# Weights of a mixture of 1x1 convolutions: one SBUF tensor per expert, moved off a common multiple of 512 bytes

**Profile.** How to read it: one execution, slowest core, us unless ns; L and a number is a source line. 1 busy time by engine, 2 the same in 40 slices (tenths; PEclk the granted TensorE clock), 3 DMA queues, 4 the chain that set the end, 5 groups by cost and what they waited for, 6 DMA issues and landing times.

```text
span 2456.9 us, 27415 instructions
## 1 busy us (share of the span) xinstructions
PE 2443.2 (99%) x11368; PEld 2012.2 (82%) x11368; DVE 1372.8 (56%) x2637; ACT 462.6 (19%) x735; POOL 53.3 (2%) x36
## 2 busy tenths in 40 slices
PE   8999999999999999999999999999999999999999
PEld 6888888888888888888888888888888888888887
DVE  8755546455554656546555464555546465465443
ACT  3211111111211121111111121112111211111111
POOL 0000000000000000000000000000000000000000
PEclk9999999999999999999999999999999999999999
DMA  5222022211222113121220223112221131212210
GB/s 185 90 85 100 28 90 83 102 67 51 75 85 92 67 51 119 41 92 67 86 98 27 91 80 105 67 51 71 89 92 67 51 115 45 92 67 67 78 47 26
DMA packets 127516, 189.55 MB, mean 77 GB/s; under 512 B 16032, under 2 KB 80800, under 8 KB 127392
## 3 DMA queue, kind: packets, MB, share of 16 engines
q1 hardware_dynamic: 127392, 187.80, 22.3%
HBM read 146.03 MB, written 41.75 MB: 76 GB/s over the span
## 4 chain that ended last, share of the span: by engine, by line
PE 98%; DVE 1%; DMA 1%; ACT 0%; issue 0%; POOL 0%; SPq 0%; DVEq 0%; POOLq 0%
PE y_ps L473 16%; PE y_ps L474 16%; PE y_ps L475 16%; PE z_ps L454 16%; PE z_ps L455 16%; PE z_ps L456 16%; PE g_ps L313 1%; PE z_ps L431 0%; DMA rows<-rows_dram 0%; DMA x_raw<-in_x 0%; DMA rows_dram<-wrow 0%; PE z_ps L894 0%; POOL rstd L280 0%; DVE res L530 0%; DVE h_lo L512 0%
## 5 line engine op out<-in xcount | busy, mean ns | idle before, releaser
L501 DVE SCALAR_TENSOR_TENSOR hid<-z_ps,b_sb,rows 128x512 f32<-128x512 f32 x583 | 435.9, 748 | 871.7 <-PE z_ps L456 745.7
L508 ACT ACTIVATE h_hi<-hid 128x512 fp32r<-128x512 f32 x588 | 369.7, 631 | 1737.2 <-DVE hid L501 1731.7
L473 PE MATMUL y_ps<-h_lo,w_hi 128*128 128x512 f32 x1764 | 686.5, 389 | 0.6 <-DVE h_lo L512 0.6
L475 PE MATMUL y_ps<-h_hi,w_hi 128*128 128x512 f32 x1764 | 686.2, 389 | 0.0
L474 PE MATMUL y_ps<-h_hi,w_lo 128*128 128x512 f32 x1764 | 686.2, 389 | 0.0
L454 PE MATMUL z_ps<-x_lo,w_hi 128*128 128x512 f32 x1737 | 677.7, 390 | 0.0
L455 PE MATMUL z_ps<-x_hi,w_lo 128*128 128x512 f32 x1737 | 676.2, 389 | 0.0
L456 PE MATMUL z_ps<-x_hi,w_hi 128*128 128x512 f32 x1737 | 675.8, 389 | 0.0
L512 DVE SCALAR_TENSOR_TENSOR h_lo<-hid,h_hi 128x512 fp32r<-128x512 f32 x588 | 400.9, 682 | 2.9 <-ACT h_hi L508 2.7
L473 PEld LDWEIGHTS y_ps<-h_lo,w_hi 128*128 128x128 f32 x1764 | 331.1, 188 | 70.4 <-DVE h_lo L512 1.0
L475 PEld LDWEIGHTS y_ps<-h_hi,w_hi 128*128 128x128 f32 x1764 | 331.1, 188 | 68.9
(11 more groups left out here) (102 smaller groups left out, 322.8 us busy)
## 6 DMA issues: line engine op xcount, KB each, us to landing
rows<-rows_dram SPq DMA_DIRECT2D x48, 1280.0 KB, 8.1
x_raw<-in_x SPq DMA_DIRECT2D x62, 588.0 KB, 6.0
res<-in_x SPq DMA_DIRECT2D x18, 768.0 KB, 5.6
out<-res SPq DMA_DIRECT2D x17, 768.0 KB, 4.3
rows_dram<-w_in SPq DMA_DIRECT2D x30, 98.0 KB
w_in<-in_w SPq DMA_DIRECT2D x3, 576.0 KB, 10.6
res<-in_x SPq DMA_DIRECT2D x2, 744.0 KB, 6.6
out<-res SPq DMA_DIRECT2D x2, 744.0 KB, 4.0
```

Source lines behind the costliest of these rows:

```text
L473: nc.tensor.matmul(y, w2_hi[:, e, k, ms], h_lo[:, slot], start=first, stop=False)
L475: ins = nc.tensor.matmul(y, w2_hi[:, e, k, ms], h_hi[:, slot], start=False, stop=last)
L501: nc.vector.scalar_tensor_tensor(hid[:, q % HIDS], z_ps[:, q % ZB], b1_sb[:, e, k:k + 1], coef, ALU.add, ALU.mult).then_inc(scaled, 1)
L508: nc.scalar.activation(h_hi[:, q % RING], hid[:, q % HIDS], ACT.Relu).then_inc(hhi_ready, 1)
```

**Timings so far.**

| What | Value |
|---|---|
| median of 3 runs | 2458.89 us |
| profiled execution, span | 2456.9 us |
| PE busy | 2443.2 us, 99% of the span, 11368 instructions |
| PEld (weight loads) busy | 2012.2 us, 82% |
| VectorE busy | 1372.8 us, 56% |
| ScalarE busy | 462.6 us, 19% |
| mean granted TensorE clock | 1.000, its upper level of 2.4 GHz |
| chain that ended last | PE 98%, DVE 1%, DMA 1% |

**Reference program.**

```python
v = groupnorm(x, 32 groups)
top_v, top_i = top_k(softmax(v_pixels @ gate_w + gate_b), 2)
wmap = softmax(top_v)                                   # two weights of a pixel
present = (top_i[:, :, None] == arange(4)).any(0)       # (rank, expert), over all pixels
coef = einsum('ke,kbhw->ebhw', present, wmap)
hdn = relu(einsum('bchw,edc->ebdhw', v, w1) + b1)
y = einsum('ebdhw,eod->ebohw', hdn, w2) + b2
out = x + einsum('ebohw,ebhw->bohw', y, coef)
```

**Change tried.** The four weight tensors (all experts in each) become one tensor for each expert that holds its four matrices one behind the other. The expert's tensors are padded by 32, 32, 64 and 0 bytes, and the first one's content starts 16 bytes in. Two small tensors of 256 bytes, `stT` and `st`, are placed ahead of and behind the rows of h. Modulo 512 bytes, the weights of experts 0 to 3 then start 16, 32, 64 and 128 bytes behind the rows of x, and the rows of h start 256 bytes behind those of x. Instructions, their order and their waits are the same.

```diff
         x_hi = sb("x_hi", [P, 2, NJ, T], f32r)
         x_lo = sb("x_lo", [P, 2, NJ, T], f32r)
+        stT = sb("stT", [P, 2, GROUPS_PER_32, 4])
         h_hi = sb("h_hi", [P, RING, T], f32r)
         h_lo = sb("h_lo", [P, RING, T], f32r)
-        w1_hi = sb("w1_hi", [P, E, NJ, HID], f32r)
-        w1_lo = sb("w1_lo", [P, E, NJ, HID], f32r)
-        w2_hi = sb("w2_hi", [P, E, NK, C], f32r)
-        w2_lo = sb("w2_lo", [P, E, NK, C], f32r)
+        st = sb("st", [P, 2, 32])
+
+        w1_hi, w1_lo, w2_hi, w2_lo = [], [], [], []
+        for e, skew in enumerate((8, 8, 16, 0)):
+            w_of = sb(f"w_of{e}", [P, 4 * NJ * HID + skew], f32r)
+            for i, part in enumerate((w1_hi, w1_lo, w2_hi, w2_lo)):
+                at = i * NJ * HID + (4 if e == 0 else 0)
+                part.append(w_of[:, at:at + NJ * HID].rearrange("p (j d) -> p j d", j=NJ))
...
-                    nc.tensor.matmul(z, w1_hi[:, e, j, ks], lo, start=(j == 0), stop=False)
-                    nc.tensor.matmul(z, w1_lo[:, e, j, ks], hi, start=False, stop=False)
-                    ins = nc.tensor.matmul(z, w1_hi[:, e, j, ks], hi, start=False, stop=(j == NJ - 1))
+                    nc.tensor.matmul(z, w1_hi[e][:, j, ks], lo, start=(j == 0), stop=False)
+                    nc.tensor.matmul(z, w1_lo[e][:, j, ks], hi, start=False, stop=False)
+                    ins = nc.tensor.matmul(z, w1_hi[e][:, j, ks], hi, start=False, stop=(j == NJ - 1))
...
-                    nc.tensor.matmul(y, w2_hi[:, e, k, ms], h_lo[:, slot], start=first, stop=False)
-                    nc.tensor.matmul(y, w2_lo[:, e, k, ms], h_hi[:, slot], start=False, stop=False)
-                    ins = nc.tensor.matmul(y, w2_hi[:, e, k, ms], h_hi[:, slot], start=False, stop=last)
+                    nc.tensor.matmul(y, w2_hi[e][:, k, ms], h_lo[:, slot], start=first, stop=False)
+                    nc.tensor.matmul(y, w2_lo[e][:, k, ms], h_hi[:, slot], start=False, stop=False)
+                    ins = nc.tensor.matmul(y, w2_hi[e][:, k, ms], h_hi[:, slot], start=False, stop=last)
```

More of the change, by code:

```diff
@@ L126, in conv_moe @@
         st6 = sb("st6", [P, NJ * HALVES, 6])
-        st = sb("st", [P, 2, 32])
-        stT = sb("stT", [P, 2, GROUPS_PER_32, 4])
         pad = sb("pad", [1, 1])
@@ L407, in weight_lo @@
             dve.wait_ge(whi_ready[which], e + 1)
-            nc.vector.tensor_tensor(lo[:, e].rearrange("p j d -> p (j d)"), src[e],
-                                    hi[:, e].rearrange("p j d -> p (j d)").bitcast(f32),
+            nc.vector.tensor_tensor(lo[e].rearrange("p j d -> p (j d)"), src[e],
+                                    hi[e].rearrange("p j d -> p (j d)").bitcast(f32),
                                     ALU.subtract).then_inc(ready, 1)
@@ L428, in mm1_early @@
                     for j in range(NJ):
-                        w = (w1_hi, w1_lo)[term[0] == "l"][:, u, j, ks]
+                        w = (w1_hi, w1_lo)[term[0] == "l"][u][:, j, ks]
                         x = (x_hi, x_lo)[term[1] == "l"][:, 0, j]
@@ L742, in weight_hi @@
                 act.wait_ge(loaded[e], 16)
-                nc.scalar.copy(hi[:, e].rearrange("p j d -> p (j d)"), src[e]).then_inc(whi_ready[which], 1)
+                nc.scalar.copy(hi[e].rearrange("p j d -> p (j d)"), src[e]).then_inc(whi_ready[which], 1)
             weight_hi(0, 0)
@@ L893, in _ @@
                 for k in range(NK):
-                    nc.tensor.matmul(z_ps[:, k], w1_hi[:, 0, j, k * P:(k + 1) * P], x_hi[:, 0, j],
+                    nc.tensor.matmul(z_ps[:, k], w1_hi[0][:, j, k * P:(k + 1) * P], x_hi[:, 0, j],
                                      start=(j == 0), stop=False)
```

**Predicted.** TensorE was taken as the bound, 10,584 matmuls at 226.7 ns making 2,399 of 2,459 us. A downward swing of 2,646 x 13.3 ns = 35 us gave 2,424 us, range 2,345 to 2,497.

**After the run.** New time over old: 1.0243, so slower.

The changed kernel takes 2518.81 us (median of 3 runs, 2518.36 to 2519.03) against 2458.89 before: ratio 1.0243, 95% interval [1.0226, 1.0259]. It is slower by 59.9 us. The profiled span is 2516.7 us, the mean granted TensorE clock is 1.000, so 2.4 GHz, as before.

What follows compares the result with a forecast made beforehand.

Steps and rivals of the forecast that it cites:

- TensorE is the bound: Whole kernel: the chain of waits is 98% TensorE; 10,584 matmuls at 226.7 ns cost 2,399 of 2,459 us.
- the change can act only through the spacing of matmuls: All matmuls: only addresses move, so it pays only by how weight read and row read meet in SBUF.
- the spacing isn't a constant: After the gate products: spacing is 240 ns and falls back to 226.7 within some fifteen matmuls; phase is worth 13.3 ns.
- The rival: All matmuls: the two reads never meet, 240 ns come from instruction supply, nothing changes: 2,459 us, chance 0.3.
- the 240 ns: Spacing after the gate products, claimed to come from loads and rows out of their usual phase, 13.3 ns above 226.7.
- a swing of the same size, downwards: One expert's quarter of the matmuls: 2,646 x 13.3 ns = 35 us saved, so 2,424 us.
- the other side that I named: One expert's quarter: shared alignment is the good case, offsets hold it at 240 ns, 2,494 us; slower 0.25.
- h's 256 bytes: Rows of h: they lie 256 bytes off after the change, counted among the moved addresses; no separate size given.
- formula for the back-to-back gap: All matmuls: the skill page's 215.8 ns for 512 columns would make 2,343 us; no row shows it.

**Why the prediction was wrong.**

The main cause: the change gave the weight slices an offset of 16 to 128 bytes to the rows of x and h (the inputs and the hidden rows that stream through TensorE), and with it the matmuls, which fill the whole time, run at a spacing (from one start to the next) of about 233 ns, where they ran at 226.7 while slices and rows began at the same place modulo 256 bytes. Over 10,584 matmuls the loss of 59.9 us is 5.7 ns each. With the experts' offsets of 16, 32, 64 and 128 bytes alone, and h at its old place, the kernel takes 2518.5 us, as the changed kernel with 2518.8 does. With those offsets taken out and all the rest of the change kept, it takes 2459.0 us; with h put back as well and everything moved by 32 bytes, 2459.1.

Point by point:

- That TensorE is the bound and that the change can act only through the spacing of matmuls: right. The chain is 98% TensorE before and after, and the excess of 1.20 us in a tile, read from the starts of its matmuls, makes 59 of the 59.9 us.
- That the spacing isn't a constant and that an offset of addresses shifts it: this held. Offsets of 16 to 128 bytes, with the same instructions, moved the time by 2.43%. The rival, that the weight read and the row read never meet and nothing changes, fell, and its reading that the 240 ns behind a gate product (the short group of matmuls for the gate) come from instruction supply doesn't explain a spacing that addresses change.
- That the 240 ns come from loads and rows that have lost their usual phase is not shown. In the trace of before, the loads start within 10 ns of a matmul's start both at 226.7 ns and, from the second matmul behind a gate product on, at 240 ns; with all experts at 16 bytes they do so at 226.7 and at 233.3 ns. When the reads themselves take place, the trace doesn't tell.
- The step that failed is the sign: I took "a swing of the same size, downwards, for one expert's quarter of the matmuls", 35 us less, and the kernel became 59.9 us slower. No product of any expert fell below 226.7 ns on average. No row of the trace before gave a reason for the downward direction. The trace of before had a hint against it: right behind the gate product the spacing was 240 ns and then fell to 226.7 within about a dozen matmuls, so 226.7 was where the aligned streams settled, and only spacings above it had been seen to last over several matmuls.
- The size failed too, and so did the other side that I named, one expert's quarter held at 240 ns, 2,494 us. All four experts pay, each by 5 to 7 ns in nearly every stage (27 matmuls) in place of one by 13.3; only the first products of expert 0, at 16 bytes, kept 227 ns, in about two tiles of three.
- I treated h's 256 bytes as part of the disturbance. They are worth nothing, 2459.0 against 2458.8 us.

The Trainium skill says in "TensorE: Matmul & The Clock Gate", step-by-step section, that loading the next tile's weights doesn't take read bandwidth from the running matmul. If that meant that the loads leave the matmuls' spacing alone, these runs don't agree: with the weights moved against the rows, matmuls went from 226.7 to 233 ns, and with the loads (and the channels they make) halved, from 226.7 to 230.0. Whether it is bandwidth that they share, no run shows. The same page's formula for the back-to-back gap gives an estimate of 215.8 ns for 512 columns at full clock; none of these kernels came down to it as a mean, the lowest being 226.7.

What stays open is why the addresses matter inside SBUF or TensorE. My simple account, a price for each weight column read, was tried by halving the loads and fell. Which offsets below 256 bytes might be free, other than zero, was not settled. The padding also moved what lies behind the weights (raw images, coefficients, results), by 128 bytes against x in the changed kernel and 32 with all experts at 16 bytes, and no run kept these in place. A clash of VectorE's reads and writes there with the matmuls doesn't show: by the starts in the traces, the spacing in the changed kernel is 232.4 ns while VectorE is busy and 232.3 while it is idle, and with all experts at 16 bytes it is 233.3 in a high stretch either way. That the new place of the raw images acts through the gate products, too, is not excluded; alone it can't explain that the changed kernel's spacing goes between 227.0 and 233 ns with the expert inside one stretch.

**What to carry to other kernels.**

In a kernel that lives on back-to-back matmuls with a weight load each, the address of the weights relative to the moving rows is part of the tuning: here 16 to 128 bytes cost 2.4% and 256 bytes nothing, so padding or a small tensor allocated between the two can cost time with no instruction changed. Read the spacing from the starts of the matmuls over a known count, stage by stage, since busy shares stay at 99% either way. Before shifting an offset, see where the spacing settles after a disturbance: here it fell from 240 back to 226.7 ns, and the three kernels with full loads and an offset that was no multiple of 256 bytes were all slower (2505.0 to 2518.8 us). One case doesn't make that a rule, but a forecast of a gain needs a row that shows a lower spacing, and here none did.

**What the runs showed of the hardware.**

- The spacing locks. With all weights 16 bytes off, a whole stretch between two gate products, 648 matmuls, runs at 226.7 ns or at 233.3 ns, and each switch falls on a gate product. One address layout thus has two speeds in one run; 5 of 15 stretches, every third, had the lower one, and the kernel took 2505.0 us.
- With slices and rows at the same place modulo 256 bytes, the stretches all fell to 226.7 ns by themselves: so in the kernel before, with h alone moved by 256 bytes, and with everything moved by 32 (2458.9, 2459.0 and 2459.1 us).
- Smaller weight loads can be slower: 64 columns in place of 128, with half of the output channels left out, shortened the load from 188 to 135 ns and raised the aligned kernel from 2458.7 to 2491.9 us.
